# Merging the setup into the engines' programs, and squaring the spectra on ScalarE, in a decoder layer

### What is the reference?

```python
x = x + attn(layernorm(x))          # spectral attention
x = x + xattn(layernorm(x), ctx)    # 16 heads of 16 values, with softmax
x = x + ffn(layernorm(x))

def unit_projection(x):
    f = fft(x); return ifft(f / (abs(f) + 1e-8)).real
def attn(x):
    query, keys, values = (unit_projection(x @ W.T + b) for W, b in ((Wq, bq), (Wk, bk), (Wv, bv)))
    s = cumsum(bind(keys, values), axis=1)     # bind: product of the spectra
    return unbind(s, query)                    # product with the conjugate spectrum
def xattn(Q, K):
    Qp = Q @ Wq + bq; Kp = K @ Wk + bk; Vp = Kp @ Wv + bv
    O = layernorm(Qp + softmax(Qh @ Kh.T / 4) @ Vh, g0, b0)      # per head
    return layernorm(O + gelu(O @ Wo + bo), g1, b1)
def ffn(x):                                    # xr, xk mix each row with the one before
    return sigmoid(xr @ W_r.T) * (square(relu(xk @ W_k.T)) @ W_v.T)
```

### What does the change do?

The setup block and the tiles that it alone used are gone; its work stands at the head of each engine's program in the attention block. Raw weights and intermediate tiles now lie in tiles that the pipeline fills later (`spec`, `sq`, `q_rows`, `o_sb`, `heads`, `probs`, `oT`). The loads come in another order, in three groups with their own semaphores, and the loads of the first x and ctx stand before those of most weights. ScalarE makes the high parts of the weights, VectorE the low ones, those of `wk`, `idft`, `wq`, `wv` behind steps -2 and -1, and the rows of the biases behind step 0; the first moments of x are taken before the transform is done. The squares of the spectra move from GpSimd, which read `spec`, to ScalarE, which reads the PSUM bank a second time. All five engines get a new order in their steps, the pieces a new order over the banks, and the offsets of `spec_1`, `turn_o0`, `store_q`, `stack_k`, `stack_q`, `q_low`, `load_c` and of the last maxima change by one step.

```diff
-        with ExitStack() as tmp:
...
-            N_FIRST_LOADS, N_LOADS = 7, 16
-
-            with nc.Block() as block:
-                @block.sync
...
-                    load(ab[:], attn_b)
-                    load(cols[:], columns)
-                    load(tri_sb[:], tri)
-                    load_weight(dft_sb[:], dft)
-                    for i in range(3):
-                        load_weight(aw[:, i], attn_w[i])
-                    load(full[:, B_O], rows[1].partition_broadcast(P))
-                    load(full[:, B_V], rows[0].partition_broadcast(P))
-                    load(id_sb[:], ident)
-                    for dst, src in ((wq_raw, wq), (wk_raw, wk), (wv_raw, wv), (idft_raw, idft)):
-                        load_weight(dst[:], src)
-                    load(vec[:], rows[4:6].partition_broadcast(P))
-                    load(picks_sb[:], picks)
-                    assert loads[0] == N_LOADS, loads
-                    sp.wait_ge(w_in, 16 * (N_LOADS - N_FIRST_LOADS))
-                    sp.wait_ge(setup_v, SETUP_V)
-
-                @block.gpsimd
...
-                    chain(v.tensor_copy(wf[:, 0], wf_raw[:]))
-                    chain(v.tensor_tensor(wf[:, 1], wf_raw[:], wf[:, 0], ALU.subtract))
-                    v.wait_ge(w_in, 16 * (N_LOADS - N_FIRST_LOADS))
-                    chain(v.tensor_copy(idb_sb[:], id_sb[:]))
-                    chain(v.tensor_copy(tri_r[:], tri_sb[:]))
-                    for parts, raw in ((wq_sb, wq_raw), (wk_sb, wk_raw), (wv_sb, wv_raw), (idft_sb, idft_raw)):
-                        chain(v.tensor_copy(parts[:, 0], raw[:]))
-                        chain(v.tensor_tensor(parts[:, 1], raw[:], parts[:, 0], ALU.subtract))
-                    chain(v.tensor_copy(hi[:], full[:]))
-                    chain(v.tensor_tensor(rest[:], full[:], hi[:], ALU.subtract))
-                    chain(v.tensor_copy(mid[:], rest[:]))
-                    at_hi, at_mid, at_lo = (slice(at, at + 32) for at in PARTS_AT)
-                    chain(v.tensor_copy(bias_rows[at_hi], hi[at_hi]))
-                    chain(v.tensor_copy(bias_rows[at_mid], mid[at_mid]))
-                    chain(v.tensor_tensor(bias_rows[at_lo], rest[at_lo], mid[at_lo], ALU.subtract))
-                    assert n_v[0] == SETUP_V, n_v[0]
...
+X_OFF = -1
+FIRST_LOADS, RAW_LOADS = 3, 9
+WF_DONE = 2 + 6 + 3 + 3 + 2 + 1
+WEIGHTS_DONE = WF_DONE + 4
+SETUP_V = WEIGHTS_DONE + 6
-PIECES = [(5, "turn_o0"), (1, "turn_g"), (0, "spec_1"), (0, "spec_q"), (1, "inverse"), (5, "turn_o1"), (2, "proj_v"),
-          (1, "proj_k"), (2, "turn_q"), (1, "turn_h2"), (0, "cumsum"), (-1, "turn_h"), (1, "proj_q"), (3, "turn_m"),
-          (-1, "spec_0")]
+PIECES = [(0, "spec_q"), (1, "turn_g"), (1, "inverse"), (2, "proj_v"), (5, "turn_o1"), (1, "proj_k"), (1, "turn_h2"),
+          (2, "turn_q"), (-1, "turn_h"), (0, "cumsum"), (3, "turn_m"), (-1, "spec_0"), (1, "proj_q"), (-1, "spec_1"),
+          (4, "turn_o0")]
...
+        early = sq[:].rearrange("p s i n -> p (s i n)")
+        late = q_rows[:].rearrange("p r s n -> p (r s n)")
+        made = probs[:].rearrange("p h s n -> p (h s n)")
+        aw = spec[:].rearrange("p s i n -> p (s i n)").rearrange("p (i c n) -> p i c n", i=3, c=DC)
+        dft_sb = early[:, 0:2 * D].rearrange("p (c n) -> p c n", c=DC)
...
+        wq_raw, wk_raw, wv_raw = (late[:, 2 * i * D:2 * (i + 1) * D].rearrange("p (c n) -> p c n", c=DC)
+                                  for i in range(3))
+        idft_raw = o_sb[:]
+        full = heads[:].rearrange("p a s h d -> p a (s h d)")
+        wf_raw = made[:, 0:6 * D].rearrange("p (c i n) -> p c i n", c=DC, i=3)
...
             def step(st):
                 store_x1(st, 2)
-                store_q(st, 2)
-                load_c(st, 0)
-                stack_k(st, 2)
-                stack_q(st, 2)
+                load_x(st, -2)
                 store_o(st, 5)
                 store_k(st, 1)
-                load_x(st, -2)
                 store_m(st, 3)
                 stack_m(st, 3)
-
-            run_steps(sp, step, FIRST_STEP, LOOP_FIRST, LOOP_STEPS, END_STEP)
+                store_q(st, 1)
+                stack_k(st, 1)
+                stack_q(st, 1)
+                load_c(st, -1)
+
+            def load_weight(dst, src, done):
+                sp.dma_start(dst, src.rearrange("(c p) n -> p c n", p=P)).then_inc(done, 16)
+
+            load_weight(dft_sb, dft, first_in)
+            load_weight(aw[:, 0], attn_w[0], aw_in[0])
+            sp.dma_start(ab, attn_b).then_inc(first_in, 16)
+            sp.dma_start(tri_sb, tri).then_inc(first_in, 16)
+            load_weight(aw[:, 1], attn_w[1], aw_in[1])
+            load_weight(aw[:, 2], attn_w[2], aw_in[2])
+            sp.dma_start(w.ident[:], ident).then_inc(w_in, 16)
+            for t in range(FIRST_STEP, 0):
+                step(Step(t))
+                if t == FIRST_STEP:
+                    for dst, src in ((wk_raw, wk), (idft_raw, idft), (wq_raw, wq), (wv_raw, wv)):
+                        load_weight(dst, src, raw_in)
+                    sp.dma_start(w.cols[:], columns).then_inc(raw_in, 16)
+                    sp.dma_start(full[:, B_O], rows[1].partition_broadcast(P)).then_inc(raw_in, 16)
+                    sp.dma_start(full[:, B_V], rows[0].partition_broadcast(P)).then_inc(raw_in, 16)
+                    sp.dma_start(w.vec[:], rows[4:6].partition_broadcast(P)).then_inc(raw_in, 16)
+                    sp.dma_start(w.picks[:], picks).then_inc(raw_in, 16)
+            run_steps(sp, step, 0, LOOP_FIRST, LOOP_STEPS, END_STEP)
 
             for r in range(R):
                 n = 16 * len(range(r, B, R))
@@ -668,17 +590,23 @@
                     pe.wait_ge(h2_done, st.after(off))
...
+                    if not st.past(off):
+                        pe.wait_ge(setup_v, WEIGHTS_DONE)
...
             def step(st):
-                piece(st, "turn_o0")
-                max_scores(st, 2, 3)
+                max_scores(st, 3, 3)
                 exp_scores(st, 7, 5)
+                piece(st, "spec_q")
                 piece(st, "turn_g")
-                piece(st, "spec_1")
-                piece(st, "spec_q")
-                max_scores(st, 3, 3)
                 exp_scores(st, 0, 4)
                 attend(st, 1, 5)
                 max_scores(st, 4, 3)
                 exp_scores(st, 1, 4)
                 piece(st, "inverse")
+                piece(st, "proj_v")
+                max_scores(st, 5, 3)
                 exp_scores(st, 2, 4)
-                max_scores(st, 5, 3)
                 piece(st, "turn_o1")
-                piece(st, "proj_v")
                 piece(st, "proj_k")
+                max_scores(st, 6, 3)
+                piece(st, "turn_h2")
+                piece(st, "turn_q")
                 exp_scores(st, 3, 4)
-                max_scores(st, 6, 3)
-                piece(st, "turn_q")
-                piece(st, "turn_h2")
                 max_scores(st, 7, 3)
                 attend(st, 0, 4)
+                exp_scores(st, 4, 4)
                 max_scores(st, 0, 2)
-                exp_scores(st, 4, 4)
+                piece(st, "turn_h")
                 piece(st, "cumsum")
-                piece(st, "turn_h")
                 exp_scores(st, 5, 4)
                 max_scores(st, 1, 2)
-                piece(st, "proj_q")
-                exp_scores(st, 6, 4)
                 piece(st, "turn_m")
                 piece(st, "spec_0")
-
-            pe.wait_ge(buffers_set, BUFFERS)
+                piece(st, "proj_q")
+                max_scores(st, 2, 2)
+                exp_scores(st, 6, 4)
+                piece(st, "spec_1")
+                piece(st, "turn_o0")
+
+            pe.wait_ge(first_in, 16 * FIRST_LOADS)
...
+            pe.wait_ge(w_in, 16)
+            pe.wait_ge(setup_v, WF_DONE)
             run_steps(pe, step, FIRST_STEP, LOOP_FIRST, LOOP_STEPS, END_STEP)
...
+            def square(st, i, off):
+                if not st.live(off):
+                    return
+                name = ("spec_0", "spec_1", "spec_q")[i]
+                if st.past(off):
+                    act.wait_ge(mag_done, st.after(off, 1))
+                act.wait_ge(pe_done[name], st.after(off))
+                if i == 2:
+                    act.activation(sq[:, :, 2], work[name][:].rearrange("p (s n) -> p s n", s=ST), ACT.Square) \
+                        .then_inc(sq_done[2], 1)
+                else:
+                    act.activation(flat(sq[:, i, 0:2]), work[name][:], ACT.Square).then_inc(sq_done[i], 1)
...
             def step(st):
-                spectrum_out(st, 1, 0)
                 exps(st, 7, 5)
                 spectrum_out(st, 2, 0)
+                square(st, 2, 0)
                 turned_hi(st, 1, "turn_g", gT, "inverse", gT_hi)
                 exps(st, 0, 4)
                 exps(st, 1, 4)
                 values_out(st, 1, 5)
                 log_squares(st, 0)
                 magnitudes(st, 0)
+                exps(st, 2, 4)
```

(210 more changed lines are left out.)

76 lines of the change are left out of this document (removed).

### Where does the old version spend its time?

One profiled execution on the slowest core, in us unless ns is written; L12 is line 12 of the kernel. 1 busy time (PEld: TensorE's weight loads), 2 busy tenths in 40 slices (PEclk: granted clock), 3 DMA queues, 4 the chain that ended last, 5 costly groups with the idle time before them and its releaser, 6 DMA issues. The chain is left out here.

```text
span 1294.5 us, 27894 instructions
## 1 busy us (share of the span) xinstructions
PE 1124.3 (87%) x8868; PEld 889.4 (69%) x8868; DVE 1055.0 (82%) x2338; ACT 858.1 (66%) x1378; POOL 682.3 (53%) x1070
## 2 busy tenths in 40 slices
PE   2267799999999999999999999998664799999997
PEld 2156677777777777777777777775432688888886
DVE  5256889999999999999999999997420698999885
ACT  0234478778887788778877887776433477766664
POOL 0545556565656566655656566654101465566562
PEclk8668899999999999999999999999865899999999
DMA  2115576567656755576556765765401233322321
GB/s 89 33 41 135 115 144 156 120 159 152 145 130 156 150 133 142 138 154 141 149 120 160 153 149 120 163 140 133 86 14 58 81 98 97 92 86 90 97 91 41
DMA packets 135738, 150.42 MB, mean 116 GB/s; under 512 B 10112, under 2 KB 115072, under 8 KB 135680
## 3 DMA queue, kind: packets, MB, share of 16 engines
q1 hardware_dynamic: 135680, 149.70, 48.0%
HBM read 89.37 MB, written 60.29 MB: 116 GB/s over the span
## 5 line engine op out<-in xcount | busy, mean ns | idle before, releaser
L1059 DVE TENSOR_REDUCE neg_max<-n_pair 128x4 f32<-128x1024 f32 x256 | 312.9, 1222 | 49.6 <-PE n_pair L705 47.7
L791 ACT ACTIVATE probs<-t_pair 128x1024 f32<-128x1024 f32 x256 | 262.0, 1023 | 100.4 <-PE t_pair L722 54.2
L722 PE MATMUL t_pair<-q_stack,k_stack 51*128 51x256 f32 x1024 | 127.3, 328 | 29.1 <-DMA q_stack<-m_scratch 14.6
L705 PE MATMUL n_pair<-k_stack,q_stack 48*128 48x256 f32 x1024 | 125.5, 324 | 30.0 <-DVE neg_max L1059 29.1
L705 PEld LDWEIGHTS n_pair<-k_stack,q_stack 48*128 48x128 f32 x1024 | 79.3, 191 | 80.7 <-DVE neg_max L1059 48.4
L740 PE MATMUL bank<-probs,v_sb 128*32 128x256 f32 x2048 | 134.4, 407 | 0.0
L1282 POOL TENSOR_TENSOR o_sb<-q_rows,heads 128x256 f32<-128x256 f32 x64 | 47.0, 734 | 150.8 <-DVE heads L1074 150.8
L722 PEld LDWEIGHTS t_pair<-q_stack,k_stack 51*128 51x128 f32 x1024 | 80.0, 192 | 61.9 <-ACT probs L791 25.1
L643 PE MATMUL bank<-wf,hT 128*128 128x512 f32 x384 | 108.4, 419 | 4.1 <-DVE hT L1039 3.4
L1210 POOL TENSOR_TENSOR sq<-spec 128x512 f32<-128x512 f32 x96 | 108.2, 1151 | 5.0 <-ACT spec L884 4.6
L1181 POOL TENSOR_TENSOR var_eps<-moments,eps_sb 128x2 f32<-128x2 f32 x64 | 12.6, 198 | 173.3 <-DVE moments L998 172.7
(11 more groups left out here) (166 smaller groups left out, 2961.5 us busy)
## 6 DMA issues: line engine op xcount, KB each, us to landing
k_scratch<-k_parts SPq DMA_DIRECT2D x32, 512.0 KB, 3.3
q_scratch<-q_parts SPq DMA_DIRECT2D x32, 512.0 KB, 4.3
k_stack<-k_scratch SPq DMA_DIRECT2D x64, 256.0 KB, 6.4
q_stack<-q_scratch SPq DMA_DIRECT2D x64, 256.0 KB, 7.2
x_sb<-in_x SPq DMA_DIRECT2D x32, 256.0 KB, 3.5
cT<-in_ctx SPq DMA_DIRECT2D x32, 256.0 KB, 5.7
x_rows<-x1b SPq DMA_DIRECT2D x32, 256.0 KB, 2.4
k_stack<-k_scratch SPq DMA_DIRECT2D x64, 128.0 KB, 5.1
```

Of the source, the lines that this page charges most:

```text
L705: last = pe.matmul(n_pair[:, 512 * c + s * S:512 * c + (s + 1) * S], q_stack[rows, r, j, s * P:(s + 1) * P], k_stack[rows, r, j], start=Tr ...
L722: last = pe.matmul(t_pair[:, 512 * c + s * S:512 * c + (s + 1) * S], k_stack[rows, r, j, s * P:(s + 1) * P], q_stack[rows, r, j], start=Tr ...
L791: act.activation(probs[:, 2 * (j % 4):2 * (j % 4) + 2].rearrange("p h s n -> p (h s n)"), t_pair[:], ACT.Exp, scale=SOFTMAX_SCALE).then_in ...
L1059: v.tensor_reduce(neg_max[:, st.slot(off), :, 2 * j:2 * j + 2].rearrange("p s c -> p c s"), n_pair[:].rearrange("p (c s n) -> p c s n", c= ...
```

### How fast was the old version?

| | |
|---|---|
| time, median of 3 runs (lowest to highest) | 1297.84 us (1297.09 to 1299.67) |
| the profiled execution: its own time | 1296.43 us |
| span of its trace | 1294.5 us |
| mean granted TensorE clock (1 is full) | 0.936 |
| TensorE busy | 1124.3 us, 87% |
| VectorE busy | 1055.0 us, 82% |
| ScalarE busy | 858.1 us, 66% |
| GpSimd busy | 682.3 us, 53% |

### What was predicted before the run?

It took a chain at the start, and TensorE and VectorE together in the middle, to bound the kernel. Start, middle and end summed as 1297.8 - 20 - 19 - 3 = 1256 us, range 1236 to 1278.

### What happened to the run time?

Change in run time: -5.8%.

The changed kernel takes 1223.94 us (median of 4 runs, 1222.45 to 1224.04), the kernel before 1298.11 us on the same chip. The ratio is 0.9425, with a 95% interval of 0.9409 to 0.9441: 74 us less.

A forecast was written before the change was run, and what follows sets the result against it.

The forecast's parts named there:

- The start: Before the batches' first matmul: with x there early, the first turn begins near 24 us against 45.3; 20 us off.
- The steady stretch: Middle of the kernel: of TensorE's idle 1.3 us a step, 0.7 us goes over 28 steps, 19 us off.
- The products held up by GpSimd's squares: Steady steps: VectorE's products of the spectra take 1.26 us, held up by the squares, against 0.41 just after a square.
- VectorE's relief: Steady steps: without GpSimd's squares, two products give back 1.7 of VectorE's 24.4 us a step.
- I take half: Steady steps: at most TensorE's idle 1.3 us a step can go; half of it, 0.7 us, is taken.
- The end: End of the pipeline: o is turned a step earlier, 3 us off.
- The way to the other side: ScalarE's three squares delay exponentials by 1.8 us in each of 32 steps: 58 us lost, near 1335 us; slower 0.08.

### Why was the prediction right about the start and wrong about the steady stretch?

The change saved 74 us, against a forecast of 42 with a range that ended at 1236 us. The main cause of the surplus is the steady stretch: in every step of 26.18 us TensorE stood idle 1.32 us, and the change left 0.26 us of that and steps of 25.08 us. It took two parts of the change at once. With the setup merged and only the orders new the kernel took 1257.2 us, with only the squares moved to ScalarE 1273.9 us, with both 1223.9 us; a step took 25.99, 25.96 and 25.08 us, against 26.06 us with neither. In the kernel before, TensorE waited for maxima that VectorE took late, behind two products that ran beside GpSimd's squares, and for a PSUM bank that ScalarE read late. These two waits are not the whole: with the squares moved and that bank read early, but the orders otherwise old, a step still took 25.82 us, and in 25 steps TensorE waited 9.4 us for exponentials and 7.7 us for maxima. Which other moves of the new orders end those waits stays open. So does what the old orders would give with GpSimd's squares put behind the products, where ScalarE gets no new work; that was not tried.

- The start, forecast at 20 us: right. With the setup merged and nothing else changed the kernel took 1276.7 us, 19 us less than the kernel before beside it. The first turn of a batch began at 25.2 us where "near 24" was said. How much of it is due to the loads, to the end of the setup block and to GpSimd's earlier fill was not taken apart.
- The products held up by GpSimd's squares: right. The product `kv_cross` went from 1.26 to 0.41 us, and there are two in a step. With all the squares still on GpSimd, but started only when the products were done, the kernel took 1228.8 us with steps of 25.07 us. So in the steady steps it mattered that the two no longer ran at the same time, and not that the squares went to ScalarE; the change itself, with the squares there, was 5 us faster, outside the steady steps. The Trainium skill, in "SBUF — State Buffer", section "Who interferes with whom", says that a VectorE instruction with two inputs in SBUF contends with a GpSimd instruction that reads SBUF, and that the second to issue waits for the first. These traces agree: the products lost 0.85 us each, while the maxima, which read PSUM, took 1.22 us in both kernels.
- VectorE's relief, forecast at 1.7 us a step: right for these two products, but VectorE's busy time fell by only 0.9 us a step, as another product, `g_odd`, grew from 0.41 to 1.52 us beside other work of GpSimd.
- The steady stretch, forecast at 0.7 us over 28 steps, 19 us: this is the step that failed. The idle time of 1.3 us was read rightly, though a step took 26.18 us and not 25.8, the count of 62 maxima being cut at both ends. But "I take half" had no row behind it: 1.06 of the 1.32 us went, a step fell by 1.1 us, and 25 steps by 27.6 us. And the forecast gave this gain to VectorE's relief alone; with the squares moved and the orders old a step fell by 0.1 us. The new orders, which had no term in the middle, were needed for the rest.
- The filling of the pipeline had no term in the sum. From the first batch's sums to the seventh's the time fell by 13.0 us. The merged setup alone gave 0.7 of them, the squares moved as well 3.2, the orders instead 5.3, and the orders with GpSimd's squares put behind the products 11.8: again it took both. The waits are in part others than in the steady steps: for `bound_parts` from GpSimd they fell from 5.7 to 1.1 us, for the bank that ScalarE read late from 4.5 to 0.4, for maxima only from 6.2 to 5.5. TensorE's busy time fell as well, by 4.8 us, with the mean granted clock up from 0.86 to 0.90.
- The end, forecast at 3 us from the earlier turning of `o`: 10.6 us. It came with the new orders: the stretch behind the last sums was 403.6 us with the orders but not the moved squares, and 412.4 us with neither. TensorE's waits for the rows of the maxima to return from memory fell from 10.6 to 4.6 us there. Which of the orders' moves did this was not tried; the third maxima of each batch now comes a step earlier, which fits.
- The way to the other side, ScalarE's squares delaying the exponentials by 1.8 us a step, came only in small part: with the squares on ScalarE and the old orders TensorE waited 0.4 us a step for exponentials, and a step was still no longer than without. After the whole change the view of waits lists none for exponentials in the steady steps.

### What carries over to other kernels?

When an engine is busy 95% of a steady stretch, list each of its remaining waits with its releaser, before sizing a change that cures one: here two waits of about a microsecond and half a microsecond a step were listed. An edit that took one of them away left the step at 26.0 us, taking both away by the smallest edits left 25.8 us, as other waits came up, and only the new orders together with undisturbed products brought 25.1 us. Measure a step by the distance between two marks many steps apart, not by a count in a window. And where VectorE multiplies two tensors of SBUF, look at what GpSimd reads at that time: holding GpSimd's squares back by about 1 us brought the same step (25.07 us) as taking them away from it (25.08 us).

### What did the runs show that was not expected?

- A new order can move a collision of GpSimd with VectorE rather than end it. After the change `g_odd` takes 1.52 us beside GpSimd's `c_parts` (1.48 us), where it took 0.41 us before. TensorE is busy 99% of the steady stretch, so this can cost little now; the kernel without it was not tried.
- A fill by GpSimd probably stretched VectorE's small products too: six of them with a scalar operand took 5.95 us beside the fill of `k_stack`, and 1.90 us in the kernel before, where the fill came later. TensorE stood 1.56 us for the last of them. In the six traces with a merged setup VectorE came to its setup's first reduction between 7.34 and 7.73 us, as the loads landed, but TensorE's matmuls behind the products began at 15.34 us in all six: what ended the products was not the loads, and GpSimd's fill, which waits for no load, fits. It was not tried without the fill.
